# Gathering 41 of 49 columns of node tops after the first super's window copies, and the second super's rounds eight units later and every three units

### What does this kernel compute?

```
def _gat_conv(x, W, att_src, att_dst, bias, src, dst, n_nodes):
    h = x @ W
    a_src = h @ att_src
    a_dst = h @ att_dst
    e = a_src[src] + a_dst[dst]
    e = jnp.where(e > 0, e, NEG_SLOPE * e)
    m = jax.ops.segment_max(e, dst, num_segments=n_nodes)
    ex = jnp.exp(e - m[dst])
    denom = jax.ops.segment_sum(ex, dst, num_segments=n_nodes)
    alpha = ex / denom[dst]
    msg = alpha[:, None] * h[src]
    out = jax.ops.segment_sum(msg, dst, num_segments=n_nodes)
    return out + bias
```

### What was edited?

POOL waits, between the first part of the gathers (8 columns) and the second (41), until ScalarE has made the four copies of x and y rows of the layer's first super. The sides of the second part are made after unit 22 instead of 14, and the second super's rounds begin at unit 24 instead of 16. For every super the rounds are three units apart instead of four.

```diff
     node_parts = [(0, TILES), (TILES, NB)]
-    REST_AT, REST_XY_AT = 14, 16
-    XY_AT, XY_STEP, FLUSH_AT, FLUSH_STEP, ACT_AHEAD, DVE_AHEAD = 4, 4, 2, 5, 6, 3
+    REST_AT, REST_XY_AT = 22, 24
+    XY_AT, XY_STEP, FLUSH_AT, FLUSH_STEP, ACT_AHEAD, DVE_AHEAD = 4, 3, 2, 5, 6, 3
...
                 for part, (k0, k1) in enumerate(node_parts):
+                    if part:
+                        pool.wait_ge(window_copied, 4 * (layer * NS + 1))
                     for k in range(k0, k1):
                         pool.indirect_dma_start(
                             out=node_tops[:, k:k + 1], out_offset=None, in_=run_tops,
```

### What did one profiled run look like?

The page is one execution under the profiler, slowest core; times in us unless marked ns, Lnnn a source line. Parts: engine busy times, 40 slices in busy tenths (PEclk is TensorE's granted clock), DMA queues, the critical chain, the costliest instruction groups (busy, mean ns, idle before and its releaser), DMA issues. The chain is left out here.

```text
span 5037.7 us, 98620 instructions
## 1 busy us (share of the span) xinstructions
PE 4143.7 (82%) x35974; PEld 3676.3 (73%) x35974; DVE 3985.5 (79%) x6059; ACT 2807.5 (56%) x3925; POOL 2206.2 (44%) x2116
## 2 busy tenths in 40 slices
PE   4588888888888888887596888888879788888884
PEld 3477777777777777775475888888867578888884
DVE  4477767677677777775585999999968599999997
ACT  2244444444444444443201899999940089999996
POOL 7777777777777777776303100111110220011111
PEclk7799999999999999998697999999989899999997
DMA  5577777777777777777373211222227512122221
GB/s 172 165 203 226 206 208 208 209 206 214 203 214 202 217 212 213 216 215 198 95 241 125 60 57 56 68 62 64 62 49 243 170 46 63 56 67 61 62 61 50
DMA packets 774547, 721.12 MB, mean 143 GB/s; under 512 B 106779, under 2 KB 642387, under 8 KB 774220
## 3 DMA queue, kind: packets, MB, share of 16 engines
q10 hardware_dynamic: 383570, 310.71, 22.6%
q1 hardware_dynamic: 322714, 271.27, 18.0%
q0 software_dynamic: 67936, 135.03, 8.9%
HBM read 539.16 MB, written 177.56 MB: 142 GB/s over the span
## 5 line engine op out<-in xcount | busy, mean ns | idle before, releaser
L589 POOL DMA_INDIRECT ring_a<-Q_table,late x1563 | 1669.9, 1068 | 476.4 <-issue 468.2
L1714 PE MATMUL ps<-tab_flat,ring_b 128*128 128x129 f32 x12152 | 1502.3, 282 | 73.2 <-DVE ring_b L1375 70.5
L1714 PEld LDWEIGHTS ps<-tab_flat,ring_b 128*128 128x128 f32 x12152 | 1440.4, 197 | 113.9 <-DVE ring_b L1375 111.7
L1364 DVE TENSOR_TENSOR work<-work 128x1024 f32<-128x1024 f32 (+1 forms) x784 | 931.4, 1188 | 43.4 <-ACT work L849 39.9
L846 ACT ACTIVATE work<-work,scores 128x1024 f32<-128x1024 f32 (+1 forms) x784 | 879.6, 1122 | 144.7 <-DVE ring_b L1375 121.4
L1375 DVE SCALAR_TENSOR_TENSOR ring_b<-work,ring_a 128x1024 f32<-128x1024 f32 (+1 forms) x784 | 929.1, 1185 | 4.0 <-PE ps L1714 3.7
L1583 PEld LDWEIGHTS ps<-work,tab_flat 128*128 128x128 bf16 x7936 | 795.6, 142 | 180.9 <-issue 174.8
L1583 PE MATMUL ps<-work,tab_flat 128*128 128x49 bf16 x7936 | 875.1, 273 | 0.1
L849 ACT ACTIVATE work<-work,slope_src 128x1024 f32<-128x1024 f32 (+1 forms) x784 | 868.1, 1107 | 0.0
L1116 DVE TENSOR_TENSOR_SCAN work<-ring_b,work,ps 128x512 f32<-128x512 bf16 x391 | 498.1, 1274 | 427.3 <-PE ps L1556 426.0
L1143 DVE TENSOR_TENSOR tab_flat<-digit_of,ring_b 128x1280 bf16<-128x1280 bf16 x806 | 646.0, 801 | 204.3 <-PE ps L1583 203.8
(11 more groups left out here) (262 smaller groups left out, 4532.2 us busy)
## 6 DMA issues: line engine op xcount, KB each, us to landing
work<-low_rows SPq DMA_DIRECT2D x312, 320.0 KB, 4.0
ring_b<-rank_rows ACTq DMA_DIRECT2D x194, 512.0 KB, 5.5
run_max<-tab_flat ACTq DMA_DIRECT2D x194, 512.0 KB
ring_a<-counts SPq DMA_DIRECT2D x98, 896.0 KB, 4.9
work<-P_compact SPq DMA_DIRECT2D x787, 64.0 KB
work<-P_compact ACTq DMA_DIRECT2D x776, 64.0 KB
counts<-ring_a ACTq DMA_DIRECT2D x62, 784.0 KB
ring_a<-Q_table,late POOLq DMA_INDIRECT x1563
```

The costliest lines, as they stand in the source:

```text
L589: pool.indirect_dma_start(out=q_ring[:, g % RING, j - j0, :], out_offset=None, in_=Q_table, in_offset=bass.IndirectOffsetOnAxis(ap=srcT_i[ ...
L1364: vector.tensor_tensor(e_ring[:, u % 3, 0:n], e_ring[:, u % 3, 0:n], f_ring[:, u % 2, 0:n], ALU.max).then_inc(weighed, 1)
L1714: m = tensor.matmul(sums_of(tau), lhsT=a_ring[:, u % RINGA, (tau - a) * P:(tau - a + 1) * P], rhs=tab[:, h, 0:F + 1], start=(h == 0 and (t ...
```

### What were the times without the change?

| | |
|---|---|
| time, median of 3 runs | 5053.47 us (5038.87 to 5065.15) |
| profiled execution's own time | 5038.93 us |
| its span | 5037.7 us |
| VectorE busy over the span | 3985.5 us (79%) |
| TensorE busy | 4143.7 us (82%) |
| ScalarE busy | 2807.5 us (56%) |
| POOL busy | 2206.2 us (44%) |
| gathers of node tops (L638), both layers | 98, median 944 ns, longest 1972 ns |
| VectorE idle before the sides, two layers of two parts | 38.4 us in 4 waits |
| of these, before the second part | 3.33 us in the first layer, 3.94 us in the second |
| VectorE busy from 3000 to 3200 us | 199.44 of 200 us |

### Did it help?

Run time stayed within half a per cent, up by 0.49%.

The changed kernel took 5073.22 us (median of 31 runs, 5049.28 to 5096.48) where the kernel before, run beside it, took 5047.22 us (31 runs). The ratio is 1.0049, 95% interval 1.0038 to 1.0059, so it is 19 to 30 us slower. The forecast was 5072 us against a time before of 5053, 19 us slower, with a range of 5052 to 5090; it gave 0.65 to a difference within 0.5% and 0.30 to a slower kernel beyond that, and the measured 0.49% lies on that border. The profiled execution of the changed kernel took 5058.63 us, span 5057.4, against a span of 5037.7 before: 19.7 us more.

The account below looks back on a forecast made before the run. VectorE was taken to bound the message stage, so only its waits count: about 9 us more in each layer, 18 us in all, plus 1 us for denser rounds, on 5053 us gave 5072 us, range 5052 to 5090.

Parts of the forecast that it names:

- VectorE sets the end of this stage, so its waits are the sum: Message stage, either layer: each unit costs VectorE one maximum and one mask, 2.325 us; only its waits can change the time.
- The two paces of the gathers: POOL's gathers in each layer: 1.25 us each while VectorE stands, 1.91 us each once it runs units.
- The landing of the last gather: End of the first layer's second gather part: last gather starts near 2817 us and lands near 2819 to 2820 us.
- Eight units do not pay for the delay: Sides after unit 22: 18.6 us gained does not cover 20 later gathers; wait some 12.5 instead of 3.3 us.
- What the wait was to protect: First super's window loads, without gathers beside them: a gain of 0 to 1 us a layer.
- The denser rounds: ScalarE gets a 0.6 us copy every three units instead of four and absorbs most; 1 us added in all.
- The other side of the forecast: First super starts 5 us earlier, gathers near 1.5 us, VectorE hardly waits: about 5040 us; no chance of its own.

### Why the kernel became slower, and why the forecast held

**The main cause.** The 41 gathers of the second part start some 24 us later, behind the first super's window copies, and nearly all of them then run beside VectorE's work. The sides need them after unit 22, and they land 12 to 13 us too late. In the profiled executions VectorE's waits before these sides grew from 3.33 and 3.94 us to 12.16 and 13.48 us, 18.4 us in all, and the two message stages grew by 9.2 and 10.5 us, 19.7 us in all, which is the whole difference of the two spans. With the added wait taken out of the changed kernel again, these waits were zero and the stages 27.3 us shorter, 7.6 us below those of the kernel before; in time it lies between 11 us below and 8 us above the kernel before, where the changed kernel lies 19 to 30 us above. With the added wait alone in the old kernel the waits were 24.64 and 25.9 us and the stages 42.4 us longer.

**VectorE sets the end of this stage, so its waits are the sum.** Right. VectorE is busy 199.44 of 200 us in the steady stretch, and the waits of 18.4 us more came back as 19.7 us of stage. The other 1.3 us are of the size of what moved elsewhere in the stage: 1.6 us more wait on ScalarE, 1.0 us less on TensorE.

**The two paces of the gathers.** The forecast took 1.25 us a gather while VectorE stands, 1.91 us while it works, with a switch at the first maximum and another when VectorE stops. Right, and it is this that makes the change lose. The changed kernel's trace has 33 gathers begun when unit 22 ends (forecast 32), those beside VectorE's work at (2805.93 - 2751.97) / 29 = 1.86 us, and 8 more at 1.25 us; the last starts at 2816.93 us (forecast 2817). At 1.25 us throughout, the 41st gather would have started at 2748.2 + 40 x 1.25 = 2798 us, before the end of unit 22 at 2807 us. That the slow pace is VectorE's doing was tried by shortening its instructions in the first super from 1.2 to 0.29 us (one tile of eight, the rest left out of the sums): all gathers took 0.94 to 1.05 us, the pace was 1.25 us, and VectorE waited 1.60 us although its units passed faster.

**The landing of the last gather.** Right by luck. The forecast let the last gather land 2 to 3 us after its start, and no row it named shows that: in the kernel before, the last gather starts at 2785.93 us and the sides at 2791.65 us, 5.7 us later. In the changed kernel the sides start 2.3 us after the last gather, at 2819.24 us (forecast 2819 to 2820), because no load of counts is in flight beside it any more. With 5.7 us the forecast's own sum would have given some 3 us more in each layer, about 5079 us, still inside its range. The measured wait adds up only with this: in the first layer the last gather starts 31.0 us later, unit 22 ends 18.8 us after unit 14 did, and the landing is 3.4 us shorter, 31.0 - 18.8 - 3.4 = 8.8 us more.

**Eight units do not pay for the delay.** Right. The sides are needed 8 x 2.325 = 18.6 us later. Twenty gathers that had run free at 1.25 us each, while the window copies were made, now run later and mostly at the slow pace, so the last one starts 31.0 us later. (The 28 gathers that the forecast calls done at 2747.8 us are 28 begun, which leaves its twenty as they are.) What the wait was to protect was worth little: from the first gather to the first maximum it took 2751.34 - 2714.10 = 37.24 us before and 2751.49 - 2714.49 = 37.00 us after. The wait wins 0.2 us for the first super, within the 0 to 1 us allowed for it.

**The denser rounds.** The forecast added 1 us for ScalarE's extra copies. The stages with rounds three units apart and nothing else changed were 1.2 us shorter than before in one execution, with 2.4 us more wait on ScalarE, 2.0 us less on TensorE and 0.9 us less before the sides. The term is too small to be told from zero. Timed, that kernel had a ratio of 1.0017, interval 0.9992 to 1.0042, so the times alone leave up to 21 us open.

**The other side of the forecast,** that gathers beside the window loads cost the first super 5 us and that POOL would keep near 1.5 us a gather, failed on both counts: 0.2 us, and a pace of 1.86 us.

**What stays open.** The timed difference is 19 to 30 us, its middle 25, while forecast and traces give 19 to 20. Single executions of one kernel lie up to 54 us apart (5012.65 to 5066.31 us for the kernel before on one chip), and the first gather of node tops, before which nothing was changed, starts anywhere from 2690.5 to 2725.6 us in the six traces. The lower end of the interval meets the traces; whether some 5 us more hide in untraced executions was not settled.

### What carries over to other kernels?

Price a batch of POOL's indirect gathers at two rates, beside an idle VectorE and beside a busy one, and put it into time that VectorE spends waiting anyway. When a wait moves such a batch behind the start of VectorE's work, its consumer may come no sooner than the batch's new start plus its whole time at the slow rate and its landing; moving the consumer by as much as the batch was moved is not enough. Here that is, as an estimate from the changed kernel's trace, 2751.97 + 37 x 1.86 + 2.3 = 2823 us, the end of unit 29 (2807.1 + 7 x 2.325) and not of unit 22; no run tried it. And look at what is in flight beside the last transfer of the batch: its landing belongs to the wait. When the expected difference is less than the scatter of whole executions, measure the touched stage in the traces from its first to its last instruction.

### What did the runs show of the hardware?

A gather that POOL starts 0.06 us or more into a VectorE instruction with two inputs in SBUF does not end until 0.8 to 0.9 us after that instruction has. One that starts within 0.01 us of the instruction's start takes its usual 0.94 us. In the changed kernel's timeline:

```profile
2755.85 1.22 DVE L1366 TENSOR_TENSOR work<-work 128x1024 f32<-128x1024 f32 x1
2755.92 1.96 POOL L640 DMA_INDIRECT node_tops<-run_tops,end_i  x1 [0.31 <-issue]
...
2756.98 1.22 DVE L1377 SCALAR_TENSOR_TENSOR ring_b<-work,ring_a 128x1024 f32<-128x1024 f32 x1
...
2758.18 0.94 POOL L640 DMA_INDIRECT node_tops<-run_tops,end_i  x1 [0.30 <-issue]
2758.19 1.25 DVE L1366 TENSOR_TENSOR work<-work 128x1024 f32<-128x1024 f32 x1
```

The first gather starts 0.07 us after a maximum and takes 1.96 us, ending 0.9 us after the mask that followed has started: it sat out the maximum but got in at its end. The second starts 0.01 us before a maximum and takes 0.94 us; the maximum takes 1.25 us where 1.21 to 1.22 us is usual. So POOL loses up to 1.0 us to VectorE, and VectorE 0.04 us to POOL. ScalarE's exponentials alone do no harm: they begin at 2749.27 us, and the two gathers started between then and the first maximum at 2751.49 us keep 0.94 us. With VectorE's instructions cut to 0.29 us, 40 of the 41 gathers of the first layer took 0.94 or 0.95 us beside them.

The Trainium skill, "SBUF — State Buffer", section "SBUF: two separate sides", says that GpSimd and VectorE share a pair of SBUF ports under an exclusive lock, which a VectorE operation with two SBUF inputs takes against a GpSimd operation that reads SBUF, and that whichever comes second is blocked for the whole instruction. The delay of POOL and the run with short instructions agree with it; that the loser blocks for the whole instruction agrees for POOL but not for VectorE here, which lost 0.04 us beside a 0.94 us gather. No run here varied the number of inputs, so that the second input is what matters is not shown.

How soon a gather lands depended on what was in flight. With a load of 896 KB of counts beside it, the last gather of a layer landed 5.1 to 5.7 us after its start (both layers of the kernel before and of the one with only the rounds three units apart); with none, 2.3 us (both layers of the changed kernel and of the kernel before with POOL's wait alone). In the kernel with short VectorE instructions, without such a load, the sides began 3.2 and 3.6 us after the last gather, which is not explained. The gathers in the middle of the batch show the same: in the changed kernel the one started at 2782.58 us landed in 2.2 us, the one started at 2786.09 us, beside a load of counts issued at 2786.13 us, in 5.0 us, though both took POOL 0.94 us.
